# DLRM tower: eleven tables by matmul instead of twelve, 60 row gathers instead of 56, repeated features in the spare slots

**Profiler page.** The page is one execution under the profiler, slowest core; times in us unless marked ns, Lnnn a source line. Parts: engine busy times, 40 slices in busy tenths (PEclk is TensorE's granted clock), DMA queues, the critical chain, the costliest instruction groups (busy, mean ns, idle before and its releaser), DMA issues.

```text
span 118.8 us, 2752 instructions
## 1 busy us (share of the span) xinstructions
PE 107.6 (91%) x1086; PEld 95.1 (80%) x1086; DVE 74.2 (62%) x171; ACT 75.5 (63%) x172; POOL 68.2 (57%) x63
## 2 busy tenths in 40 slices
PE   4999999999999999966995999879999989976992
PEld 3798888888888888746994999849999779964990
DVE  2798999999999999986099069020791020780000
ACT  5599989799999897950286068540783430783222
POOL 2787778878877788787776777777730000000000
DMA  1969999976776993471121211212210000000000
GB/s 34 267 204 372 362 381 315 333 243 244 263 242 170 332 337 104 116 221 44 50 66 44 63 52 50 65 46 52 63 44 0 0 0 6 6 3 0 0 0 1
DMA packets 8578, 15.44 MB, mean 130 GB/s; under 512 B 2163, under 2 KB 2163, under 8 KB 8566
## 3 DMA queue, kind: packets, MB, share of 16 engines
q1 hardware_dynamic: 6774, 11.60, 28.7%
q0 software_dynamic: 1792, 3.67, 11.3%
HBM read 15.27 MB, written 0.00 MB: 128 GB/s over the span
## 4 chain that ended last, share of the span: by engine, by line
PE 48%; DVE 37%; ACT 7%; issue 6%; POOL 0%; POOLq 0%; DVEq 0%
DVE onehot L470 22%; PE gram_ps L290 14%; PE hid_ps L302 11%; DVE parts L473 6%; PE hid_ps L373 4%; DVE pairs L431 4%; ACT pairs L431 4%; PE gram_ps L250 4%; PE hid_ps L324 3%; PE hid_ps L297 3%; DVE feat L423 2%; PE turn_ps L302 2%; DVE feat L481 2%; ACT hid L583 2%; PE turn_ps L271 2%
## 5 line engine op out<-in xcount | busy, mean ns | idle before, releaser
L223 POOL DMA_INDIRECT rows<-tbl,index x56 | 67.5, 1205 | 18.4 <-issue 16.8
L250 PE MATMUL gram_ps<-onehot,parts 128*128 128x512 f32 (+1 forms) x192 | 44.0, 382 | 0.7 <-ACT onehot L558 0.6
L250 PEld LDWEIGHTS gram_ps<-onehot,parts 128*128 128x128 f32 x192 | 34.4, 191 | 7.7 <-ACT onehot L558 0.8
L470 DVE TENSOR_SCALAR onehot<-ids_sb,row_id 128x512 fp32r<-128x512 int32 (+1 forms) x77 | 31.6, 477 | 0.7 <-PE gram_ps L250 0.6
L431 ACT COPY pairs<-gram_ps 27x160 f32<-27x160 f32 (+2 forms) x64 | 17.4, 272 | 19.3 <-PE gram_ps L290 18.4
L431 DVE COPY pairs<-gram_ps 27x160 f32<-27x160 f32 (+2 forms) x64 | 19.2, 300 | 13.9 <-PE gram_ps L290 12.9
L290 PE MATMUL gram_ps<-feat 128*64 128x54 f32 x512 | 16.2, 222 | 4.0 <-DVE feat L481 1.5
L290 PEld LDWEIGHTS gram_ps<-feat 128*64 128x64 f32 x512 | 15.8, 138 | 4.9 <-issue 4.1
L302 PE MATMUL hid_ps<-pairs,w_sb 128*128 128x128 f32 x140 | 17.8, 275 | 0.0
L302 PEld LDWEIGHTS hid_ps<-pairs,w_sb 128*128 128x128 f32 x140 | 16.7, 192 | 0.0
L423 DVE COPY feat<-turn_ps 128x512 f32<-128x512 f32 x8 | 5.5, 689 | 14.5 <-PE turn_ps L271 14.4
(11 more groups left out here) (43 smaller groups left out, 54.8 us busy)
## 6 DMA issues: line engine op xcount, KB each, us to landing
table_sb<-padded SPq DMA_DIRECT2D x24, 256.0 KB, 5.3
ids_sb<-ids_rows SPq DMA_DIRECT2D x10, 256.0 KB, 4.9
w_sb<-w SPq DMA_DIRECT2D x6, 256.0 KB, 6.2
rows<-tbl,index POOLq DMA_INDIRECT x56, 5.8
w_sb<-w SPq DMA_DIRECT2D x1, 512.0 KB, 3.8
dense_rows<-dense_t SPq DMA_DIRECT2D x1, 256.0 KB, 6.7
dense_sb<-dense_pair_columns SPq DMA_DIRECT2D x1, 256.0 KB, 5.9
index<-ids SPq DMA_DIRECT2D x1, 52.0 KB, 1.8
```

What stands on the lines that cost most here:

```text
L223: pool.indirect_dma_start(rows[:, t, n, :], None, tables[f], bass.IndirectOffsetOnAxis(ap=index[:, t, f:f + 1], axis=0),).then_inc(gathere ...
L250: last = nc.tensor.matmul(lookup_bank(n), parts[n % 2][:, part, c * DIM:(c + 1) * DIM], onehot[n % 2][:, c, 0:samples(n)].rearrange("p (a ...
L470: nc.vector.tensor_scalar(onehot[n % 2][:, c, :], ids_of(n), row_id[:, c:c + 1], None, ALU.is_equal).then_inc(onehot_set_v, 1)
```

**Old kernel.**

| | us |
|---|---|
| time, median of 3 runs (lowest, highest) | 121.61 (121.12, 121.99) |
| the profiled execution's own time | 121.0 |
| its span | 118.8 |
| PE busy | 107.6 |
| DVE busy | 74.2 |
| ACT busy | 75.5 |
| POOL busy | 68.2 |
| L431 DVE copies of pair columns, 27x160 x16, mean ns of one | 315 |
| L431 DVE copies of pair columns, 27x128 x16, mean ns of one | 284 |
| L223 gathers that start from 20.82 to 50.14 us: first to last start, 16 steps | 29.32 |
| L223 gathers in the window 70 to 90 us: from issue to landing, median | 2.5 |

**Task.**

```python
e = jnp.stack([tbl_0[ids[:, 0]], ..., tbl_25[ids[:, 25]]], axis=1)
combined = jnp.concatenate([dense_features[:, None, :], sparse_features], axis=1)
interactions = jnp.einsum('bfd,bgd->bfg', combined, combined)
iu, ju = jnp.triu_indices(27, k=1)
z = interactions[:, iu, ju]
h = jnp.concatenate([z, r_dense_features], axis=1)      # 512 x 479
h = jnp.maximum(h @ W_top1 + b_top1, 0.0)               # 479 x 512
h = jnp.maximum(h @ W_top2 + b_top2, 0.0)               # 512 x 256
y = h @ W_top3                                          # 256 x 1
```

**Patch.** One table (25) goes from the matmul lookups to the gathers, so there are 15 gathers per tile. The first four gathered features take slots 0 to 3, the dense row slot 4, and slots 27 to 31 repeat slots 0 to 4 in place of zeros. With the repeats all pairs fit in four chunks, so `SLOTS` goes from 5 to 4. The memsets of the spare slots and of `pairs` go, copies into the repeated slots come: one dense copy, two copies for tiles 0 and 1, and one more copy in turns 8 and 12. Warm-up matmuls behind the spread go from 8 to 3. The order of TensorE's work after the lookups changes, and that of the other engines with it.

```diff
-MATMUL_TABLES = [1, 8, 14, 17, 18, 19, 20, 21, 22, 23, 24, 25]
+MATMUL_TABLES = [1, 8, 14, 17, 18, 19, 20, 21, 22, 23, 24]
...
-DVE_CHUNKS = [6, 6, 7, 6, 7, 6, 7, 6, 7, 6, 7, 6]
+DVE_CHUNKS = [6, 6, 7, 6, 7, 6, 7, 6, 7, 6, 7]
...
-FEATURE_AT = [0] + [f + 1 for f in MATMUL_TABLES] + [f + 1 for f in GATHER_TABLES]
-FIRST_GATHERED = 1 + LOOKUPS
 GROUP = 4
-TURNS = [(0, 0, 4), (0, 4, 8), (0, 8, 12), (0, 12, 14), (1, 0, 4), (1, 4, 8), (1, 8, 12), (1, 12, 14), (2, 0, 4), (2, 4, 8), (2, 8, 12), (2, 12, 14), (3, 0, 4), (3, 4, 8), (3, 8, 12), (3, 12, 14)]
+DENSE_SLOT = GROUP
+LOOKUP_SLOT = DENSE_SLOT + 1
+GATHER_SLOT = [n if n < GROUP else LOOKUP_SLOT + LOOKUPS + n - GROUP for n in range(GATHERS)]
+AGAIN = FEATURES
+FEATURE_AT = ([f + 1 for f in GATHER_TABLES[:GROUP]] + [0] + [f + 1 for f in MATMUL_TABLES]
+              + [f + 1 for f in GATHER_TABLES[GROUP:]])
+TURNS = [(0, 0, 4), (0, 4, 8), (0, 8, 12), (0, 12, 15), (1, 0, 4), (1, 4, 8), (1, 8, 12), (1, 12, 15), (2, 0, 4), (2, 4, 8), (2, 8, 12), (2, 12, 15), (3, 0, 4), (3, 4, 8), (3, 8, 12), (3, 12, 15)]
 TURNS_UP_TO = [sum(1 for turn in TURNS if turn[0] <= t) for t in range(TILES)]
-TURNED_BEHIND = [[], [], [0], [1], [], [2], [3], [], [4], [5], [], []]
-WARM_UPS = [2, 8]
-WARM_WAIT = 12
+TURNED_BEHIND = [[], [], [0], [1], [], [2], [3], [], [4], [], [5]]
+WARM_UPS = [2, 3]
...
-NINE = FEATURES // 3
-SLOTS = -(-NINE // 2)
-UNDER = [0, 0, 2, 2]
-OVER = [1, 1, 0, 0]
-OVER_LANES = [2 * NINE, 2 * NINE, NINE, NINE]
-COLUMNS = [len(range(g % 2, NINE, 2)) for g in range(QUAD)]
+SLOTS = 4
+UNDER = [(19, 2, 1), (4, 2, 1), (23, 2, 1), (8, 2, 1)]
+OVER = [(3, 4, 2), (15, 2, 1), (0, 11, 2), (6, 6, 2)]
+OVER_LANES = [12, 19, 12, 15]
...
-                    pe.wait_ge(rest_set, 1)
-                elif t == 2:
...
-            def layers(t, turn_inside, turn_behind):
-                for c in range(CHUNKS1):
-                    layer1(t, c)
-                    if c == 2:
-                        turn(turn_inside)
-                for k in range(CHUNKS1):
-                    layer2(t, k)
-                turn(turn_behind)
-                layer3(t)
+            def last_layer1(t, c):
+                if c == 2:
+                    pe.wait_ge(hid2_out, CHUNKS2 * t)
+                elif c == 3:
+                    pe.wait_ge(y_out, t)
+                layer1_dense(t, c, last_hid1_ps[c])
+                if c == 0:
+                    pe.wait_ge(pairs_out_v, t + 1)
+                    pe.wait_ge(pairs_out_s, 2 * t + 2)
+                layer1_pairs(t, c, last_hid1_ps[c])
             def last_layers(t):
...
             look_up(LOOKUPS - 2)
             look_up(LOOKUPS - 1)
+            for k in TURNED_BEHIND[LOOKUPS - 1]:
+                turn(k)
             gram(0)
+            look_up_rest(LOOKUPS - 2)
             turn(6)
-            look_up_rest(LOOKUPS - 2)
+            look_up_rest(LOOKUPS - 1)
             turn(7)
-            look_up_rest(LOOKUPS - 1)
-            turn(8)
-            gram(1)
             for s in range(SLOTS + 1):
                 pe.wait_ge(w1_in[s], 16)
             pe.wait_ge(w2_in, 16)
             pe.wait_ge(small_in, 64)
-            layers(0, 9, 10)
+            layer1(0, 0)
+            turn(8)
+            layer1(0, 1)
+            gram(1)
+            layer1(0, 2)
+            turn(9)
+            layer1(0, 3)
+            for k in range(CHUNKS1):
+                layer2(0, k)
+            turn(10)
+            layer3(0)
+            layer1(1, 0)
+            layer1(1, 1)
             turn(11)
             gram(2)
-            layers(1, 12, 13)
+            layer1(1, 2)
+            turn(12)
+            layer1(1, 3)
+            for k in range(CHUNKS1):
+                layer2(1, k)
+            turn(13)
+            layer3(1)
             layer1(2, 0)
             layer1(2, 1)
             turn(14)
+            layer1(2, 2)
             turn(15)
             gram(3)
-            layer1(2, 2)
             layer1(2, 3)
             for k in range(CHUNKS1):
                 layer2(2, k)
+            last_layer1(3, 0)
             layer3(2)
+            last_layer1(3, 1)
+            last_layer1(3, 2)
+            last_layer1(3, 3)
             last_layers(3)
...
-        def bring_out_turned(copy, k):
+        def bring_out_turned(copy, k, at=None):
             t, first, end = TURNS[k]
-            slots = feat[:, bass.ts(t, P // BLOCK), FIRST_GATHERED + first:FIRST_GATHERED + end, :]
+            at = GATHER_SLOT[first] if at is None else at
+            slots = feat[:, bass.ts(t, P // BLOCK), at:at + end - first, :]
             return copy(slots.rearrange("p a f b -> p f a b"),
                         turn_ps[k % 2][:, 0:end - first, :].rearrange("p f (a b) -> p f a b", b=BLOCK))
-        def bring_out_columns(copy, t, q, g, lanes, block):
-            first = NINE * block + g % 2
-            at = FEATURES * (q % BESIDE)
-            source = gram_ps[LANE * q:LANE * q + lanes, :, at + first:at + NINE * (block + 1):2]
-            to = pairs[t % 2][LANE * g:LANE * g + lanes, 0:COLUMNS[g], LANE * q:LANE * (q + 1)]
-            return copy(to, source.rearrange("p n f -> p f n"))
+        def bring_out_columns(copy, t, q, g, lanes, columns):
+            first, a, b = columns
+            first += FEATURES * (q % BESIDE)
+            source = gram_ps[LANE * q:LANE * q + lanes, :, first:first + 2 * a]
+            source = source.rearrange("p n (i j) -> p n i j", j=a)[:, :, :, 0:b + 1:b]
+            to = pairs[t % 2][LANE * g:LANE * g + lanes, :, LANE * q:LANE * (q + 1)]
+            return copy(to.rearrange("p (i j) n -> p i j n", j=2), source.rearrange("p n i j -> p i j n"))
         def bring_out_under(copy, t, q):
             for g in range(QUAD):
...
-                    nc.vector.tensor_copy(feat[:, :, 0, :], dense_rows[:, :].rearrange("p (m j) -> p m j", j=BLOCK)).then_inc(dense_out, 1)
-            nc.vector.memset(feat[:, :, FEATURES:LANE, :], 0.0).then_inc(rest_set, 1)
-            for n in range(2):
-                nc.vector.memset(pairs[n][:, :, :], 0.0).then_inc(pad_set, 1)
+                    nc.vector.tensor_copy(feat[:, :, DENSE_SLOT, :], dense_rows[:, :].rearrange("p (m j) -> p m j", j=BLOCK)).then_inc(dense_out, 1)
+            nc.vector.tensor_copy(feat[:, :, AGAIN + DENSE_SLOT, :], dense_rows[:, :].rearrange("p (m j) -> p m j", j=BLOCK))
+            for t in range(2):
+                dve.wait_ge(turn_out_v, 2 * t + 1)
+                tile = feat[:, bass.ts(t, P // BLOCK), :, :]
+                nc.vector.tensor_copy(tile[:, :, AGAIN:AGAIN + GROUP, :], tile[:, :, 0:GROUP, :]).then_inc(again_set, 1)
...
+            def first_turned_out(k):
+                dve.wait_ge(turn_done, k + 1)
+                bring_out_turned(nc.vector.tensor_copy, k)
+                bring_out_turned(nc.vector.tensor_copy, k, AGAIN).then_inc(turn_out_v, 1)
+            pairs_out(0)
             turned_out(6)
-            pairs_out(0)
-            turned_out(8)
+            first_turned_out(8)
             pairs_out(1)
             turned_out(10)
             pairs_out(2)
-            turned_out(12)
+            first_turned_out(12)
             turned_out(14)
             pairs_out(3)
...
             pairs_of(0, 2)
             rest_result(LOOKUPS - 2)
-            turned_out(7)
             pairs_of(0, 3)
             rest_result(LOOKUPS - 1)
-            pairs_of(1, 2)
+            turned_out(7)
             relu1(0, 0)
             relu1(0, 1)
-            pairs_of(1, 3)
-            turned_out(9)
+            pairs_of(1, 2)
             relu1(0, 2)
             relu1(0, 3)
+            pairs_of(1, 3)
             relu2(0)
+            turned_out(9)
             result_out(0)
+            relu1(1, 0)
+            relu1(1, 1)
             turned_out(11)
             pairs_of(2, 2)
-            relu1(1, 0)
-            relu1(1, 1)
-            pairs_of(2, 3)
             relu1(1, 2)
             relu1(1, 3)
+            pairs_of(2, 3)
             relu2(1)
+            result_out(1)
             turned_out(13)
-            result_out(1)
             relu1(2, 0)
             relu1(2, 1)
+            relu1(2, 2)
             turned_out(15)
             pairs_of(3, 2)
-            relu1(2, 2)
             relu1(2, 3)
             pairs_of(3, 3)
             relu2(2)
+            relu1(3, 0)
             result_out(2)
-            for c in range(CHUNKS1):
+            for c in range(1, CHUNKS1):
                 relu1(3, c)
             last_result_out(3)
```

More of the change, by code:

```diff
@@ L128, in dlrm_tower @@
         spread_ps = [gram_ps[:, n * LANE // GRAM_BANKS:(n + 1) * LANE // GRAM_BANKS, :] for n in range(SPREAD)]
-        last_hid1_ps = [hid_ps[0][:, 0, :], hid_ps[1][:, 0, :], turn_ps[0][:, 0, :], turn_ps[1][:, 0, :]]
+        last_hid1_ps = [turn_ps[0][:, 0, :], turn_ps[1][:, 0, :], hid_ps[0][:, 0, :], hid_ps[1][:, 0, :]]
         last_hid2_ps = [gram_ps[:, c * LANE // GRAM_BANKS:c * LANE // GRAM_BANKS + CHUNKS2, :] for c in range(CHUNKS2)]
@@ L135, in dlrm_tower @@
```

(67 more changed lines are left out.)

**Effect.** The kernel now needs 4.2% less time.

| | before | after |
|---|---|---|
| time, median (lowest, highest), us | 121.80 (121.12, 122.79) | 116.73 (116.62, 116.91) |
| span of the profiled execution, us | 118.8 | 114.2 |
| PE / DVE / ACT busy, us | 107.6 / 74.2 / 75.5 | 101.3 / 68.4 / 70.7 |
| POOL busy, us | 68.2 | 72.4 |
| start of the first, second, third, fourth gram, us | 54.46, 65.03, 79.86, 97.41 | 48.84, 65.03, 79.31, 95.51 |

The ratio after to before is 0.9579 (95% interval 0.951 to 0.9649): 4.2% faster. The first gram starts 5.6 us earlier, the second at the very same time as before, the fourth 1.9 us earlier.

The account below looks back on a forecast made before the run. VectorE bounds the kernel up to the first gram, and the queue of gathers sets the fourth. Span 118.8 - 3.4 (earlier fourth gram) - 3.1 (behind it) = 112.3 us, plus 2.8 gives 115.1 us, range 112.8 to 117.6.

Parts of the forecast that it names:

- the queue of gathers: At the fourth gram: four more gathers, last start at 90.3 us, set its start at about 94.0 us, 3.4 us earlier than before.
- the path from it to the gram: After the last gather's start: it lands 2.5 us later, then the turn and its copy take 1.1 us.
- Lookups and front: Up to the first gram: dropping table 25 and replacing the memset with two copies starts that gram some 5 us earlier.
- TensorE by itself: In the middle: first-layer chunks fill waits, so the fourth gram could start near 91 us instead of 97.41.
- what the shorter lookups give back to the gathers: During the lookups: being 4 us shorter, they bring the last gather's start forward some 1.2 us, from 91.5 to 90.3 us.
- Behind the last gram: From the fourth gram to the end: fewer pair matmuls, smaller copies and overlapped layers save 3.1 us together.
- Fewer pair matmuls: Behind the fourth gram: 8 of the last tile's 40 pair matmuls go, saving 0.9 us of 4.46.
- shorter copies: Behind the fourth gram: the last tile's pair copies shrink from 160 columns to 128, saving some 0.5 us.
- the layers under the wait for pairs: Behind the fourth gram: tile 2's second and third layers and the last dense products overlap that wait, estimated at 1.7 us.
- The 2.8 us: The difference between span and time, added to the 112.3 us span to give 115.1 us.
- dearer pair copies: In four tiles: two-stride reads make copies some 60% longer, 2.7 us per tile, about 124 us; slower by over 1%: 0.02.

**Why the prediction was right, and which term was mis-sized.**

The forecast was 115.1 us (112.8 to 117.6), the measured time 116.73 us: inside the range and 1.6 us above the number. The mechanism was right in its main line, with one term mis-sized and one wait not foreseen.

**The main cause of the measured time is the queue of gathers.** The changed kernel issues 60 gathers one behind the other on GpSimd; the last one starts at 91.77 us, lands at 94.30 us, and the fourth gram (the products of the last tile) starts on it at 95.51 us. The span fell from 118.8 to 114.2 us: 1.9 us up to the fourth gram and 2.7 us behind it. It fell no further because of the queue: with only the four added gathers left out, the fourth gram started at 91.32 us, the span was 110.0 us, and the time 112.12 us in the median instead of 116.73. The prediction had named this limit and the path from it to the gram; that step was right.

**Lookups and front: right.** The forecast let the first gram start some 5 us earlier by one lookup less and by the memset that went; it started 5.6 us earlier (48.84 against 54.46 us). That TensorE by itself would reach the fourth gram near 91 us was right as well, as the 91.32 us show.

**The mis-sized term: what the shorter lookups give back to the gathers.** The prediction let lookups shorter by 4 us pull the last gather 1.2 us forward, to 90.3 us, because gathers are slower during the lookups (1.83 us from start to start) than in the quiet part behind them (1.25 us). It started at 91.77 us, so nothing of this was left: 86.53 us, its start before, and 5.0 us for the four gathers make 91.5 us. The step that failed is to treat 1.83 us as a pace that stays. Before, the first 28 steps took 49.5 us, 1.77 us each; after, the first 24 took 44.8 us, 1.87 us each. One gather alone lasted 3.61 us, through a whole run of one-hots. What sets the pace is how the gathers fall against VectorE's instructions, the one-hots above all. With the one-hots cut to 2 of 512 samples from the third lookup on, a gather between 7 and 45 us took 0.947 us in the median instead of 1.525, and the last one started at 81.92 us. With the table loads gone from the fifth lookup on, and the one-hots left, it started at 91.85 us. The one-hots are not the whole of it: a gather that started at 46.09 us, behind the last of them, lasted 1.53 us and ended 0.82 us behind the end of a low part (45.58 to 46.80 us).

How much a shorter front gives back is therefore not one number. With the new layout and 56 gathers, the last gather started at 88.42 us with twelve lookups and at 87.09 us with eleven, 1.3 us earlier, as much as the prediction had counted on. But with the old order put back, and all eleven lookups and 60 gathers left as they are, it started at 93.95 us in the traced execution. The error lies in the size, and a single trace cannot size it to better than some 2 us.

The page "SBUF — State Buffer" of the Trainium skill (section "SBUF: two separate sides") states that a DMA of GpSimd's queue has its descriptors written by GpSimd, which cannot write them while VectorE holds the port that the two share, as an instruction in a two-port mode does. The run with short one-hots and the run without table loads agree: short one-hots free the gathers, missing traffic does not. The traces also show what does not hold a gather: with VectorE copying pairs out of PSUM in the quiet part, all gathers take 0.94 to 0.95 us.

**Behind the last gram: a little less than forecast.** Fewer pair matmuls, shorter copies and the layers under the wait for pairs were put at 3.1 us; from the start of the fourth gram to the end of the span it was 21.4 us before and 18.7 us after, 2.7 us. With the old order put back, 20.0 us lay behind the gram, so the order earned 1.3 us, where the layers under the wait for pairs had been estimated at 1.7. The sum of the misses in the profiled execution: the gram 1.5 us later than forecast (95.51 against 94.0), 0.4 us less gained behind it, and 2.4 instead of 2.8 us between span and time, which gives 115.1 + 1.5 + 0.4 - 0.4 = 116.6 us, and 116.62 was measured. The 2.8 us were misread: they are the median of three executions, 121.6 us, less the span of another, whose own time was 121.0 us, so the difference within one execution was 2.2 us. This slip made up for a part of the late gram, by luck.

**Not forecast: the same queue holds TensorE earlier too.** The turn (the transposes of gathered rows) ahead of the second gram waited 2.82 us for gather 34, and TensorE's granted clock fell to 0.62 over the 3 us behind that. The second gram started at 65.03 us, as before the change; with the four gathers out, the wait was 0.48 us, the clock stayed at 1.00, and the gram started at 61.36 us. TensorE was so late by this that it reached the last turn only 0.23 us before the last gather landed. So the two holds are not added: freeing only the last gather would have gained 0.2 to 0.4 us, an estimate from that idle time and from the gap of 16.2 us between the third and the fourth gram against 15.8 us with the four gathers out; freeing only the earlier wait would have gained nothing, since the last landing stays. One of the four executions bears this out: it kept a clock of 1.00 throughout and had the same span of 114.2 us as the profiled one.

**The strongest rival, dearer pair copies, did not come true:** their reads now have two strides, and they took 283 ns each, against 284 ns for the same 128 columns before. The time of about 124 us that the prediction gave for it stood without its sum: 10.8 us in four tiles, less the 3.0 us that TensorE had in hand at the fourth gram (94.0 against 91), and the 1.7 us of overlap lost, make 124.6 us.

**What of the change earned the time.** With the twelfth table looked up by matmul again, and only 56 gathers, the kernel took 115.65 us (ratio to before 0.9567), not slower than the 116.73 us (0.9579) of the whole change. Its fourth gram started at 94.52 us, 2.9 us earlier than before, and 18.7 us lay behind it. So the four-chunk layout, the new order, the missing memsets and the fewer warm-ups earned the 4%; no run parts these, but for the 1.3 us of the order behind the last gram. Dropping the lookup was worth about 3.5 us (115.65 - 112.12) as long as no gather was added; the four gathers cost 4.6 us (116.73 - 112.12; 4.2 us by the spans of the traced executions) and take it back.

**What to carry to other kernels.**

Work that moves from a busy engine to an idle one must be counted in the queue of that engine up to its last deadline, not by its busy share: here GpSimd was 57% busy. Its last gather landed 7 us ahead of its turn before the change (89.0 against some 96.4 us); the shorter path of TensorE left 0.6 us of that (89.6 against 90.2 us, with the four gathers out), and four more gathers put the landing at 94.3 us. A pace read from a mixed stretch isn't a constant; ask which instruction of another engine makes it, and whether that stays. A shorter front earns little where a serial queue that starts at the beginning sets the end: the next gain here lies in fewer gathers, or in VectorE work that leaves them room (110.51 us with short one-hots), not in TensorE.

**What the runs showed of the hardware that was not expected.**

- In the changed kernel a gather during the lookups takes 1.18 us at least, and up to 3.61 us when it lasts through a whole run of one-hots; in the quiet part it takes 0.94 us. In the eight traces, every gather behind the first that lasts over 0.96 us, but for one of 1.03 us, ends 0.81 to 0.92 us behind the end of an instruction of VectorE on SBUF: a one-hot, a low part or a copy. In the kernel before, the gather at 52.77 us took 0.95 us under VectorE's memset of 52.12 to 54.31 us, so that one does not hold it.
- Of VectorE's instructions up to 24 us, each starts within 0.02 us of the same time in the changed kernel and in the one with eight warm-ups. Yet the gather that starts at 7.60 us in both lasted 1.32 us in one and 2.91 us in the other. The second kernel took from 115.08 to 119.09 us in its four executions.
- Table loads at 250 GB/s and more did not change the pace of the gathers: the twenty-fifth started at 47.92 us with and without them. They act on the landing: 5.9 us in the median with them, 3.1 us without.
- TensorE was idle for 2.8 us, and the granted clock behind that was 0.62 over 3 us, and 0.50, the lower of its two levels (1.2 of 2.4 GHz), from 62 to 65 us; eight matmuls took 1.92 instead of 1.06 us. An idle of 0.48 us at the same place left it at 1.00.
